# Second convolution: taps and tables loaded and rearranged one stage earlier, spectra tile cleared by GpSimd

### What is the reference?

```python
x = x + conv3x3(_gn(x), sign(weight)) / DIV                 # layer 0
x = x + irfft2(einsum(rfft2(_gn(x))[:, :, :16, :16], w1c))  # layer 1, "modes"
h = _gn(x)                                                  # layer 2
hdn = relu(h.mean(axis=(2, 3)) @ w1 + b1)
kernels = (hdn @ w2 + b2).reshape(b, 32, 3, 3)
x = x + depthwise_conv3x3(h, kernels)                       # one kernel per image and channel
x = x + row_lstm(_gn(x))                                    # layer 3, a scan over 256 columns
```

### What does the change do?

The raw taps `w2` and `b2` are loaded on ScalarE's queue at the start of the modes stage, into the tile `turn`, which that stage uses only later; VectorE rearranges them into `w2r` and `b2r` before it evacuates its first column transform, and ScalarE waits for that before it writes `turn`. The tables `g8`, `g4`, `i4` and `b1` are loaded in the modes stage too, into tiles that live through all three stages. In the second convolution SyncE loads only `i3` and `w1` (two transfers in place of eight), and VectorE neither clears `gs` nor rearranges taps; GpSimd, which cleared 32 partitions of `gs`, clears 64 more right behind them. To make room, `moved_rows` of the modes stage becomes a view of `col`.

```diff
@@ conv_phase
-            gs_cleared, gs_ready, g_ready, ... = (sem(n) for n in (...))
+            g8, g4, i4, b1, w2r, b2r = (pre[n] for n in ("g8", "g4", "i4", "b1", "w2r", "b2r"))
...
             if second:
-                set_up(sp)
+                sp.dma_start(i3[:], const["i3"].rearrange("p (a b c) -> p a b c", a=3, b=2)).then_inc(setup, 16)
+                sp.dma_start(w1[:], par["w1"]).then_inc(setup, 16)
...
                 nc.gpsimd.memset(gs[C:2 * C], 0.0).then_inc(gs_cleared, 1)
+                pl.wait_ge(gs_cleared, 1)
+                nc.gpsimd.memset(gs[2 * C:P], 0.0).then_inc(gs_cleared, 1)
+                pl.wait_ge(gs_cleared, 2)
...
             def hidden(c):
+                pe.wait_ge(setup, 32)
...
-                    pe.wait_ge(gs_cleared, 1)
-                    pe.wait_ge(gs_ready, 1)
+                    pe.wait_ge(gs_cleared, 2)
...
-            if second:
-                v.memset(gs[2 * C:P], 0.0).then_inc(gs_ready, 1)
...
-                else:
-                    v.memset(b2r[:], 0.0)
-                    chained(c, v.memset(w2r[:], 0.0))
-                    dve.wait_ge(setup, N_SETUP)
-                    for i in range(2):
...
             if second:
-                prepare(c)
                 dve.sem_inc(istat, 1)
@@ modes_phase
-        moved_rows = sb("moved_rows", [P, 2, GK, W])
+        moved_rows = col[:, 0:2].rearrange("p u (k w) -> p u k w", k=GK)
+        staged = turn[:].rearrange("p a b c -> p (a b c)")
+        pre = dict(pre, w2raw=staged[:, 0:9 * C].rearrange("p (c h w) -> p c h w", h=3, w=3),
+                   b2c=staged[0:C, 9 * C:9 * C + 9].rearrange("c (h w) -> c h w", h=3))
...
+            act.dma_start(pre["w2raw"], par2["w2"].rearrange("p (c h w) -> p c h w", h=3, w=3)).then_inc(taps_loaded, 16)
+            act.dma_start(pre["b2c"], par2["b2"].rearrange("(c h w) -> c h w", h=3, w=3)).then_inc(taps_loaded, 16)
             act.dma_start(w2raw[:], par["W2"]).then_inc(lstm_loaded, 16)
...
             act.dma_start(ew[:], const["ew"]).then_inc(inverse_loaded, 16)
+            act.dma_start(pre["g8"][:], const["g8"]).then_inc(pre_loaded, 16)
+            act.dma_start(pre["g4"][:], const["g4"]).then_inc(pre_loaded, 16)
+            act.dma_start(pre["i4"][:], const["i4"]).then_inc(pre_loaded, 16)
+            act.dma_start(pre["b1"][:], par2["b1"].rearrange("(a b) -> a b", b=1)).then_inc(pre_loaded, 16)
             act.wait_ge(link, 1)
             nc.scalar.activation(root[:], veps[:], ACT.Sqrt).then_inc(root_ready, 1)
             for nb in range(2):
                 evacuate_columns(act, copy, 0, nb, col_act)
+            act.wait_ge(taps_read, 1)
             evacuate_turned(act, copy, 0, 0, turn_act)
...
+            def taps_by_row():
+                w2r, b2r = pre["w2r"], pre["b2r"]
+                v.memset(b2r[:], 0.0)
+                chained(v.memset(w2r[:], 0.0))
+                dve.wait_ge(taps_loaded, 32)
+                for i in range(2):
+                    for kh in range(3):
+                        for kw in range(3):
+                            v.tensor_copy(w2r[:, kw, i, i + kh, :], pre["w2raw"][:, :, kh, kw])
+                        j = i + kh
+                        ins = v.tensor_copy(b2r[C * j:C * (j + 1), :, i], pre["b2c"][:, kh, :])
+                ins.then_inc(taps_read, 1)
...
+            taps_by_row()
             for nb in range(2, 4):
                 evacuate_columns(dve, copy, 0, nb, col_dve)
             evacuate_turned(dve, copy, 0, 1, turn_dve)
...
             stats_of(NGI - 1)
+            dve.wait_ge(pre_loaded, 16 * 4)
```

More of the change, by code:

```diff
@@ L73, in image, with conv_phase @@
     return t[n:n + 1]
-def conv_phase(nc, layer, src, dst, stats, xa0, xa0_loaded, plain_loaded, ist, tt, eh, ew, const, par):
+def conv_phase(nc, layer, src, dst, stats, xa0, xa0_loaded, plain_loaded, ist, tt, eh, ew, const, par, pre=None):
     second = layer == 2
@@ L106, in conv_phase @@
         ones = sb("ones", [P, WP])
-        g8 = sb("g8", [P, P])
         i3 = sb("i3", [P, 3, 2, C])
         if not second:
+            g8 = sb("g8", [P, P])
             wraw = sb("wraw", [C, C, 3, 3])
@@ L113, in conv_phase @@
         else:
[L114 to L117, removed]
+            g8, g4, i4, b1, w2r, b2r = (pre[n] for n in ("g8", "g4", "i4", "b1", "w2r", "b2r"))
             w1 = sb("w1", [C, P])
[L119 to L123, removed]
+            gs_cleared, g_ready, g_copied, y_ready, y_added = (
+                sem(n) for n in ("gs_cleared", "g_ready", "g_copied", "y_ready", "y_added"))
             pool = sb("pool", [P, 1])
@@ L139, in conv_phase @@
         taps_ready = sem("taps_ready")
-        xb_loaded = [sem(f"xb_loaded{u}") for u in range(4)]
+        xb_loaded = [sem(f"xb_loaded{u}") for u in range(FIRST)]
         xb_low_copied = sem("xb_low_copied")
@@ L158, in conv_phase @@
         K = K_IN + 2
-        N_SETUP = 16 * (8 if second else 4)
+        N_SETUP = 16 * 4
         banks_of = [0] * 3 + [4] * 4 + [0] * 2 + [4] * 4 + [0] * 3 if second else [0] * 3 + [4] * 8 + [0] * 5
@@ L171, in set_up @@
             eng.dma_start(i3[:], const["i3"].rearrange("p (a b c) -> p a b c", a=3, b=2)).then_inc(setup, 16)
-            if not second:
-                eng.dma_start(ident[:], const["ident"][0:C, 0:C]).then_inc(setup, 16)
-                eng.dma_start(wraw[:], par["w"]).then_inc(setup, 16)
-            else:
[L176 to L181, removed]
+            eng.dma_start(ident[:], const["ident"][0:C, 0:C]).then_inc(setup, 16)
+            eng.dma_start(wraw[:], par["w"]).then_inc(setup, 16)
         def high_by_act(n):
@@ L252, in body @@
                     k = HB * h
-                    pl.dma_start(xb[h % 4][0:2 * C], xa[u][2 * C:P, k:k + HB, :]).then_inc(xb_loaded[h % 4], 16)
-                    pl.dma_start(xb[h % 4][2 * C:P], xa[u][0:2 * C, k + 1:k + HB + 1, :]).then_inc(xb_loaded[h % 4], 16)
+                    pl.dma_start(xb[h % 4][0:2 * C], xa[u][2 * C:P, k:k + HB, :]).then_inc(xb_loaded[h], 16)
+                    pl.dma_start(xb[h % 4][2 * C:P], xa[u][0:2 * C, k + 1:k + HB + 1, :]).then_inc(xb_loaded[h], 16)
                 pl.dma_start(xt[u][2 * C:P, :], xa[u][0:2 * C, 0, :]).then_inc(xt_loaded[u], 16)
@@ L537, in taps @@
                 dve.wait_ge(p2v, cp.next())
+                if second:
+                    dve.wait_ge(setup, 32)
                 v.tensor_tensor(wf[u][:], wn[:], i3[:], ALU.add).then_inc(taps_ready, 1)
@@ L621, with modes_phase @@
 FW = P + QUAD - 1
-def modes_phase(nc, src, stats, weights, const, xa0, xa0_loaded, plain_loaded, ist, tt, eh, ew, par, wx, wxb, wh, bias):
+def modes_phase(nc, src, stats, weights, const, xa0, xa0_loaded, plain_loaded, ist, tt, eh, ew, par, wx, wxb, wh, bias, par2, pre):
     with ExitStack() as ctx:
@@ L688, in modes_phase @@
         prod_cleared = sem("prod_cleared")
+        taps_loaded = sem("taps_loaded")
+        pre_loaded = sem("pre_loaded")
+        taps_read = sem("taps_read")
         fold_ready = sem("fold_ready")
@@ L1489, in program @@
             ist = convs.enter_context(nc.sbuf_tensor("ist", [P, NGI, 6], F32))
+            pre = {n: convs.enter_context(nc.sbuf_tensor(n + "_pre", shape, F32)) for n, shape in (
+                ("g8", [P, P]), ("g4", [P, P]), ("i4", [P, C]), ("b1", [P, 1]),
+                ("w2r", [P, 3, 2, S, C]), ("b2r", [P, 3, 2]))}
+            taps = {"w1": x["L2_conv_w1"], "b1": x["L2_conv_b1"], "w2": x["L2_conv_w2"], "b2": x["L2_conv_b2"]}
             xa0_loaded = [convs.enter_context(nc.semaphore(f"xa0_loaded{j}")) for j in range(NCH)]
@@ L1493, in program @@
             modes_phase(nc, x1, stats1, x["L1_conv_weights1"], const, xa0, xa0_loaded, plain_loaded, ist, tt, eh, ew,
-                        lstm, wx, wxb, wh, bias)
+                        lstm, wx, wxb, wh, bias, taps, pre)
             conv_phase(nc, 2, x1, x3, stats3, xa0, xa0_loaded, None, ist, tt, eh, ew, const,
-                       {"w1": x["L2_conv_w1"], "b1": x["L2_conv_b1"], "w2": x["L2_conv_w2"], "b2": x["L2_conv_b2"]})
+                       taps, pre)
         lstm_phase(nc, x3, out, stats3, wx, wxb, wh, bias)
```

### What did one profiled run look like?

The page is one execution under the profiler, slowest core; times in us unless marked ns, Lnnn a source line. Parts: engine busy times, 40 slices in busy tenths (PEclk is TensorE's granted clock), DMA queues, the critical chain, the costliest instruction groups (busy, mean ns, idle before and its releaser), DMA issues.

```text
span 1384.1 us, 19174 instructions; the slowest of 8 cores (1370.1 to 1384.1 us)
## 1 busy us (share of the span) xinstructions
PE 1037.0 (75%) x6664; PEld 708.8 (51%) x6664; DVE 831.6 (60%) x2650; ACT 669.0 (48%) x1917; POOL 51.3 (4%) x48
## 2 busy tenths in 40 slices
PE   0499997788399899986666666668887776776772
PEld 0133432467234343336666656667777676666561
DVE  4476333666626353443446565766777777887884
ACT  0144342637074633432333333336777776776773
POOL 0000000044300000000000000000000000000000
PEclk9999999789699999998999999998999999999995
DMA  9497694993692233449930431050500502202205
GB/s 195 109 248 188 179 278 98 265 223 74 131 209 55 53 87 92 106 101 199 199 65 1 62 44 18 1 61 1 62 1 1 62 1 31 32 1 36 26 1 61
DMA packets 240592, 126.58 MB, mean 91 GB/s; under 512 B 139600, under 2 KB 239376, under 8 KB 240464
## 3 DMA queue, kind: packets, MB, share of 16 engines
q1 hardware_dynamic: 229632, 119.29, 43.2%
q0 software_dynamic: 1408, 4.49, 1.3%
q10 hardware_dynamic: 9456, 1.57, 0.9%
HBM read 70.50 MB, written 50.33 MB: 87 GB/s over the span
## 4 chain that ended last, share of the span: by engine, by line
DVE 25%; ACT 13%; PE 10%; issue 4%; DMA 2%; SPq 0%; DVEq 0%
PE sums_ls L1284 8%; ACT gate_ls L1305 7%; DVE ig_ls L1384 6%; DVE hid_ls L1397 6%; DVE cell_ls L1387 6%; DVE fc_ls L1381 4%; ACT tc_ls L1317 4%; DVE chunk_ls L1429 3%; DMA img_ls<-x 2%; PE sums_ls L1269 1%; ACT hid_ls L1313 1%; PE sums_ls L1259 1%; DVE chunk_ls L1443 1%; ACT edge_ls L1332 1%; DVE cell_ls L1407 0%
## 5 line engine op out<-in xcount | busy, mean ns | idle before, releaser
L1284 PE MATMUL sums_ls<-hid_ls,wh 128*128 128x128 f32 (+3 forms) x1568 | 275.7, 300 | 201.6 <-ACT hid_ls L1313 107.1
L1284 PEld LDWEIGHTS sums_ls<-hid_ls,wh 128*128 128x128 f32 x1568 | 211.7, 196 | 258.8 <-DVE hid_ls L1397 140.7
L309 PE MATMUL cps_l<-xb_l,wf_l 128*64 128x512 f32 x744 | 335.9, 606 | 0.0
L1305 ACT ACTIVATE gate_ls<-sums_ls,bias 128x128 f32<-128x128 f32 (+27 forms) x784 | 223.6, 332 | 143.3 <-PE sums_ls L1284 136.7
L1259 PE MATMUL sums_ls<-img_ls,wx 128*128 128x128 f32 (+10 forms) x1344 | 210.9, 274 | 4.8 <-DMA img_ls<-x 4.4
L435 ACT ACTIVATE oc_l<-cps_l,nb_l 128x512 f32<-128x512 f32 x128 | 88.0, 687 | 238.0 <-PE cps_l L309 222.8
L1317 ACT ACTIVATE tc_ls<-cell_ls 64x77 f32<-64x77 f32 (+27 forms) x392 | 108.5, 277 | 169.2 <-DVE cell_ls L1387 169.2
L1259 PEld LDWEIGHTS sums_ls<-img_ls,wx 128*128 128x128 f32 x1344 | 186.7, 195 | 5.1 <-DMA img_ls<-x 4.6
L307 PE MATMUL cps_l<-xa,wf_l 128*64 128x512 f32 x384 | 180.2, 618 | 7.9 <-issue 7.9
L1397 DVE SCALAR_TENSOR_TENSOR hid_ls<-gate_ls,tc_ls 64x93 f32<-64x93 f32 (+27 forms) x512 | 120.5, 235 | 90.6 <-ACT tc_ls L1317 87.1
L609 DVE BATCH_NORM_STATS2 ost_l<-oc_l 128x6 f32<-128x512 f32 x128 | 82.1, 684 | 146.2 <-ACT oc_l L435 146.0
(11 more groups left out here) (168 smaller groups left out, 822.7 us busy)
## 6 DMA issues: line engine op xcount, KB each, us to landing
x<-oc_l SPq DMA_DIRECT2D x252, 128.0 KB, 2.4
out_dram<-chunk_ls SPq DMA_DIRECT2D x15, 1024.0 KB, 13.2
img_ls<-x SPq DMA_DIRECT2D x6, 2048.0 KB, 31.6
xa<-in_x_dram SPq DMA_DIRECT2D x32, 256.0 KB, 11.0
xa_l<-in_x_dram SPq DMA_DIRECT2D x32, 256.0 KB, 7.8
xa<-x SPq DMA_DIRECT2D x8, 1024.0 KB, 8.6
xh_md<-x SPq DMA_DIRECT2D x8, 1024.0 KB, 13.6
xa<-x SPq DMA_DIRECT2D x32, 256.0 KB, 12.0
```

The source lines that it names most:

```text
L309: ins = nc.tensor.matmul(cps[2 * C:P, b], wf[u][:, dw], copy_b[:, :, dw:dw + W], **f)
L1284: nc.tensor.matmul(sums[:, c, m % 2, k, 0:width(c, t), tau], tile(wh, k), hid[:, (t - 1) % RING, r0:r0 + width(c, t)], start=False, stop=T ...
L1305: nc.scalar.activation(gate[k][:, r0:r1], sums[:, c, t // BATCH % 2, k, 0:r1 - r0, t % BATCH], ACT.Tanh, bias=bias[:, k:k + 1]).then_inc(g ...
```

### What were the times without the change?

| | before |
|---|---|
| time, median of 3 runs | 1393.21 us (1389.03 to 1395.03) |
| the profiled execution | 1385.89 us, span 1384.1 us |
| PE, DVE, ACT, POOL busy | 1037.0, 831.6, 669.0, 51.3 us |
| DMA | 126.58 MB, 91 GB/s in the mean |
| 340 to 380 us (end of modes, start of second convolution) | PE busy 17.61 of 40 us, PEclk 0.68 |
| 380 to 420 us | PE busy 36.96 of 40 us, DMA share 0.92 |

### Did it help?

The kernel now needs 0.58% less time.

| | before | changed |
|---|---|---|
| median time | 1391.83 us (6 runs) | 1382.74 us (6 runs) |
| ratio to the kernel before | | 0.9942, 95% interval 0.9923 to 0.9962: 8.1 us (5.3 to 10.7) lower |
| ratio when the pair was timed again | | 0.9964, 0.9948 to 0.9980: 5.0 us (2.8 to 7.2) lower |
| span of the slowest core in the profile | 1384.1 us (core 3) | 1380.5 us (core 6) |
| DVE, POOL busy | 831.6, 51.3 us | 831.6, 55.6 us |

What follows compares the result with a forecast made beforehand. The prediction took the first shifted copy's landing, not the taps, to end TensorE's idle time at the second convolution's start. 6.9 us won there less 0.5 us in the modes stage gave 6.4 us: 1386.8 us, between 1383 and 1391.5.

Steps and rivals of the forecast that it cites:

- 2 to 3 us come from elsewhere: Follow-up runs' rival: fewer transfers in the second convolution, earlier loads or the modes stage save 2 to 3 us; no chance given.
- its 10.3 us: Second convolution: time from GpSimd's issue of the first shifted copy's second half to its landing, taken as unchanged.
- the head 6.9 us shorter: Start of the second convolution: first matmul at 373.3 us in place of 380.27, 6.9 us earlier.
- a little after the borders are final: Second convolution: GpSimd, after clearing twice, is free at about 362.4 us and issues the copy's second half at 363.0.
- the 7.8 us that VectorE saves: Second convolution: without clearing and rearranging ahead of them, the statistics start at about 357.5 us in place of 365.33.
- took off 0.5 us for the work put there: Modes stage: about 4 us of VectorE work and some 2 us root delay nearly fill a 7.62 us gap.
- The way to a slower kernel that the prediction feared: Modes stage: late taps make VectorE's column evacuation and ScalarE's waits slip 8 us or so, about 1395 us; slower 0.04.
- the stated range: Whole kernel: forecast time between 1383 and 1391.5 us.
- The step that what is won at the head reaches the end: Second convolution after its first matmul: TensorE hardly waits from there, so the 6.9 us gain should reach the end.

### Why the gain came, and why the forecast of it was only nearly right

**The cause.** The change shortened one thing, the time from the start of the second convolution to its first matmul of taps: 25.0 us before, 19.3 us after in the mean of the cores, and within 0.5 us of these on each of the eight, so 5.7 us. That time (the head of the stage) is not set by the taps. It ends when the first shifted copy lands, some 10.4 us after GpSimd issues its second half, and the copy can be issued only when VectorE has written the borders, which waits for the statistics; the change lets these start 8.7 us earlier within the stage. With VectorE held up ahead of the statistics until the head was 25.3 us again, and the moved loads and rearranging left in place, the kernel took 0.9987 (0.9964 to 1.0010) of the time before the change; with a head of 27.2 us it was 0.25% slower than before. So most of the gain goes with the head; that 2 to 3 us come from elsewhere was not found in any stage, but the interval does not exclude it.

**What bounded the start.** The prediction named the copy, not the taps, as what ends TensorE's idle time, and took its 10.3 us over. That held: 10.5 us after the change, with the taps ready 3.5 us ahead of the matmul. In the kernel before, the changed one and five variants the second half was issued between 5.9 and 16.9 us into the stage, and the first matmul followed 10.35 to 10.7 us later each time (slowest cores).

**The size of the head.** The prediction had the head 6.9 us shorter; measured were 5.7. The step that failed is that GpSimd's second clear would end "a little after the borders are final" and cost only GpSimd's own time. The clear held VectorE too: the border write, 0.31 us before, took 3.30 us beside the clear and ended 0.11 us after it, so the borders became final at 7.6 us into the stage in place of some 4.7, and the second half of the copy was issued 8.8 us into the stage, where the prediction had 7.7. The statistics themselves had even started earlier than forecast, 8.7 us ahead of their old place in the stage against 7.8. With the second clear put behind the issues of the copies, and nothing else changed, the border write took 0.31 us again and the head 16.3 us. So the clear, placed where the change placed it, costs 3.0 us of head; the timed run does not settle whether they reach the end (8.2 us under the kernel before, against 8.1 and 5.0 for the change itself). By the rows some 1.8 us of this are GpSimd's own time (its clear ends 7.1 us into the stage, so it could issue the second half at 7.7 in place of 5.9), which the prediction counted, and some 1.1 us are VectorE's delay (8.8 in place of 7.7), which it did not; both are estimates. The Trainium skill, SBUF — State Buffer, section "Who interferes with whom", says that VectorE and GpSimd share one pair of ports, that `tensor_scalar` can run in a mode which takes the pair, and that the one which comes second is then blocked until the other ends. The trace agrees: two `tensor_scalar` instructions, of 128 and of 6 elements per partition, started after the clear beside them and ended 0.11 and 0.02 us after it.

**Which half of the change pays.** The prediction put the 7.8 us that VectorE saves down as one sum, of clearing and rearranging. The two halves do not add up by the time that each takes. With the taps moved and the clear left on VectorE the head was 20.5 us, 4.5 less than before; with the clear moved and the taps left it was 25.3 us, no gain, because VectorE then only waited 5.43 us for the taps' last transfer. Before the change the clear ran inside the wait for the taps. It comes onto the path only once the taps are moved. Giving it to GpSimd is then worth 1.2 us of head where the change put it, and 4.2 us (20.5 to 16.3) behind the issues of the copies.

**The modes stage.** The prediction took off 0.5 us for the work put there. On the slowest core the gap of 7.62 us ahead of VectorE's first column evacuation shrank to 1.06 us, and what ended it was TensorE, as before. ScalarE's root, behind the six more transfers, started 3.6 us later in the mean of the cores (7.0 us into the stage in place of 3.4), where the prediction had 2; but VectorE's first evacuation came at 13.3 and 14.0 us into the stage in two profiles of the changed kernel, and at 13.1 and 13.8 in two kernels without the moved work. The stage took 116.8 to 118.2 us in the six profiles with the moved work and 116.5 and 117.1 us in the two without it, so a cost of half a microsecond would fit but is not told from the spread between cores (114.2 to 118.4 us before). The way to a slower kernel that the prediction feared, taps that land late among the stage's first large loads, did not come: on the slowest core they landed 2.4 us after their issue, and VectorE did not wait for them.

**The total.** The prediction said 6.4 us in all, 1386.8 us. The medians were 9.1 us apart and the measured 1382.74 us lay 0.3 us under the stated range; the ratio gave 8.1 us (5.3 to 10.7), and a second timing 5.0 us (2.8 to 7.2). The sum lies between the two, in part by luck: the head was 1.2 us too large in it, and the 0.5 us for the modes stage, taken off, made up for some of that. The step that what is won at the head reaches the end holds only in the mean, and up to a spread that the prediction did not have. Behind the first matmul a core needs 232 to 238 us to the LSTM stage, by whether TensorE's granted clock stays whole (2.4 GHz) or drops to its lower level (1.2 GHz) for parts of two weak stretches some 85 and 130 us later; in the first of them TensorE was busy for 4.7 of 8 us. That spread is as large as the gain, and it was there before the change too (232.1 to 237.2 us). In the changed kernel the mean was 234.0 and 235.0 us, against 234.3 before. With the taps alone moved, seven of eight cores had the long form in the profile, and the time was only 1.9 us lower (4.7 lower to 1.0 higher) though the head was 4.5 us shorter. In each of seven profiles, of the changed kernel (twice) and of five variants, the sum of modes stage, head and body, as a mean of the cores and against the profile before, came within 2.6 us of the timed difference; this is no proof, as one profile stands for many runs there and the first and the last stage are left out. What decides which form a core takes was not settled.

### What carries over to other kernels?

Look for what ends a wait last, and then for what stands ahead of that in the same engine's order: here a transfer issued by a third engine, held back by preparations that the transfer did not need. A preparation that runs inside a wait is not worth its busy time: taking it away pays only once the wait itself is gone, as with the clear here, which was worth nothing before the taps were moved. Work given to an idle GpSimd is not free if VectorE runs a critical chain beside it, or if somebody waits for a transfer that GpSimd issues next: here the place for it was behind those issues, where the head was 3.0 us shorter.

### What did the runs show of the hardware?

- Beside a clear of 64 partitions by 4096 on GpSimd (3.51 us) a `tensor_scalar` of VectorE took 3.30 us in place of 0.31, and one of 6 elements 1.33 us in place of 0.23; both work from SBUF to SBUF. `bn_aggr` took 1.02 us beside the first clear as it did without one beside it. Sixteen `tensor_scalar` that read from PSUM (the tile `tps`) were not held, 1.94 us in all inside a clear of the modes stage (changed kernel, slowest core):

```profile
298.56 7.07 POOL L1067 MEMSET xh_md<- 32x4096 f32 x2 [3.09 <-PE cps_md L741]
302.87 1.94 DVE L995 TENSOR_SCALAR wxb<-tps_md 32x32 f32<-32x32 f32 x16
```

- After the same stretch of 8 us with TensorE busy for 4.70 us, one core kept its whole clock and another, at a mean of 0.78 in that stretch, fell to the lower level; their bodies were 232.1 and 238.3 us. The same program on cores of one execution differs by 6 us in one stage.
- Twelve transfers issued in a row on ScalarE's queue took 0.45 us each at first and up to 1.46 us later, so that the activation behind them started 7.3 us into the modes stage, where it had started at 3.4 us with six (slowest cores).
